# A language-model layer with mixture of experts: a new order of every engine's work in the attention loop, with the causal mask added by array quadrants

## The diff under test

In the loop, every engine's program gets another order. TensorE runs a step as: scores (first two groups); turns of back's last two groups of probabilities; mid's values; back's first half of weighed values; chosen's output projection; the turns of front and early; scores (last two groups); back's second half of weighed values; turns of mid's first two groups; front's queries and keys; the turn of the weighed values; early's projection; the turn of the attention rows; early's router part. The causal mask, added by two products of 128 x 128 with 512 columns, becomes four products of 64 x 64 with 512 columns, and `causal` gets a second copy with its row halves swapped. ScalarE and VectorE are reordered to suit. GpSimd splits the normalised row one step later, ahead of the copy of `base`. The weight setup at the start moves into the first step, and most of the first expert's preparation into the last.

```diff
 # TensorE, scores(at, two)
-                wait(eng, exp_sb, 2 * at.i + two)
-                wait(eng, dif_sb, 2 * at.i + two)
-                for q in (2 * two, 2 * two + 1):
-                    eng.matmul(S[q % 2][:, :], identb[:, :], causal[:, :], start=True, stop=False, skip_group_check=True)
+                waits_apart(eng, (const_q, 7), (exp_sb, 2 * at.i + two), (dif_sb, 2 * at.i + two))
+                for c in range(2):
+                    for r in range(2):
+                        rows, half = slice(r * HP, (r + 1) * HP), slice(c * HP, (c + 1) * HP)
+                        eng.matmul(S[r][half, :], identb[rows, rows], causal[rows, r ^ c, :], start=True, stop=False,
+                                   skip_group_check=True)
 # GpSimd, step: pow of front, counts of past, then
                 if ahead is not None:
                     gather(ahead)
+                if past is not None:
+                    waits_apart(eng, (hashed, 5), (x2_sb, past.i + 1), (x2_out[past.u], 16 * past.k))
+                    eng.tensor_copy(x_parts[:, past.u, 0:D], x2[:, past.u, :]).then_inc(x_hi, 1)
+                    waits_apart(eng, (hashed, 5), (x_hi, past.i + 1))
+                    eng.tensor_tensor(x_parts[:, past.u, D:2 * D], x2[:, past.u, :], x_parts[:, past.u, 0:D],
+                                      ALU.subtract).then_inc(x_lo, 1)
                 if mid is not None:
...
                     eng.tensor_copy(base[:, mid.u, :], new_base[:, :]).then_inc(base_sb, 1)
...
-                if chosen is not None:
-                    waits_apart(eng, (hashed, 5), (x2_sb, chosen.i + 1), (x2_out[chosen.u], 16 * chosen.k))
-                    eng.tensor_copy(x_parts[:, chosen.u, 0:D], x2[:, chosen.u, :]).then_inc(x_hi, 1)
...
-                if tail is not None and tail >= 5:
...
-                    for n in range(2 * (tail - 5), 2 * (tail - 5) + 2):
+                if tail == 7:
...
+                    for n in range(PIECES):
                         second_weights(0, early_expert[0], n)
 # ScalarE, step: probs_move(back, 2), exps(mid, 0), probs_move(back, 3), y_t, emb_t, then
+                    if isinstance(early.i, int) and early.i == 0:
+                        setup()
+                if mid is not None:
...
+                    eng.copy(v_one[:, mid.u, :].rearrange("p (h x) -> p h x", x=ROWS)[:, :, 0:HD],
+                             VB[:, 0:D].rearrange("p (h e) -> p h e", e=HD)).then_inc(v_sb, 1)
+                if front is not None:
+                    eng.wait_ge(f_r1, front.i + 1)
+                    wait(eng, base_sb, front.i)
+                    eng.activation(new_base[:, 0:D], VB[:, D:2 * D], ACT.Identity, bias=nmF[:, 0:1],
+                                   scale=aF[:, 0:1]).then_inc(sum_sb, 1)
+                if back is not None:
+                    eng.wait_ge(av_ps, 2 * back.i + 2)
+                    wait(eng, row_ps, back.i)
+                    eng.copy(av_row[:, :], AV[:, :]).then_inc(av_sb, 1)
+                if past is not None:
+                    eng.wait_ge(c_sub, past.i + 1)
+                    eng.activation(sorted_x, sorted_x, ACT.Exp, scale=1 / X_SCALE, accum_out=exp_sum).then_inc(c_exp, 1)
+                if mid is not None:
+                    exps(mid, 2)
...
+                    eng.copy(q_t[:, front.u].rearrange("p a b -> p (a b)"), FB[:, 0:2 * P]).then_inc(q_sb, 1)
                 if mid is not None:
                     probs_move(mid, 0)
                     probs_move(mid, 1)
...
 # VectorE, step: after the scores' maxima 2 and 3 and their difference
+                if past is not None and tail != 7:
+                    weights_of(past)          # waits for c_exp and x_lo
+                if chosen is not None:
+                    eng.wait_ge(o_pow, chosen.i + 1)
+                    eng.tensor_scalar(nmO[:, 0:1], rO[:, 0:1], mvO[:, 0:1], -1.0, ALU.mult, ALU.mult).then_inc(o_nm, 1)
                 if back is not None:
                     rows = AV[:, :].rearrange("p (h x) -> p h x", x=ROWS)
...
                 if front is not None:
                     keys(front)
```

More of the change, by code:

```diff
@@ L36 @@
 NEG = -1e30
+HP = P // 2
 QUARTERS, QH = 4, 4
@@ L510, in _ @@
                               pattern=[[-1, P]], channel_multiplier=1).then_inc(const_q, 1)
-            eng.affine_select(out=causal[:, :], in_=causal[:, :], compare_op=ALU.is_ge, fill=NEG, base=0,
+            eng.affine_select(out=causal[:, 0, :], in_=causal[:, 0, :], compare_op=ALU.is_ge, fill=NEG, base=0,
                               pattern=[[0, QH], [-1, P]], channel_multiplier=1).then_inc(const_q, 1)
@@ L519, in _ @@
                               pattern=[[-HD, 8]], channel_multiplier=1).then_inc(const_q, 1)
-            eng.wait_ge(const_q, 4)
+            for r in range(2):
+                eng.wait_ge(const_q, 4 + r)
+                rows = causal[r * HP:(r + 1) * HP, 1, :]
+                eng.affine_select(out=rows, in_=rows, compare_op=ALU.is_ge, fill=NEG, base=(1 - r) * HP,
+                                  pattern=[[0, QH], [-1, P]], channel_multiplier=1).then_inc(const_q, 1)
+            eng.wait_ge(const_q, 6)
             eng.affine_select(out=headmask[:, :], in_=headmask[:, :], compare_op=ALU.is_ge, fill=0.0, base=HD - 1,
@@ L656, in _ @@
         def _(eng):
-            eng.wait_ge(const_q, 5)
+            eng.wait_ge(const_q, 7)
             eng.wait_ge(const_v, N_CONST)
[L659 to L678, removed]
-                for c in range(KC):
-                    mm = eng.transpose(S[0][:, (m * KC + c) * P:(m * KC + c + 1) * P], wo_s[:, c, m * P:(m + 1) * P], ident[:, :])
@@ L693, in _, with setup @@
-            mm.then_inc(r_fold, 1)
-            eng.wait_ge(r_put, 2)
+            eng.wait_ge(ld_proj, 32)
+            def setup():
+                for c in range(KC):
+                    eng.wait_ge(p_mid, 1)
+                    mm = eng.transpose(AV[:, c * RANK:(c + 1) * RANK], centred[:, c * P:(c + 1) * P], ident[0:RANK, 0:RANK])
+                mm.then_inc(p_turned, 1)
+                eng.wait_ge(ld_att, N_ATT)
+                eng.wait_ge(r_mean, 1)
+                for c in range(KC):
+                    mm = eng.matmul(PT[0][:, 0:EXPERTS], mean_of, rw_s[:, c, 0:EXPERTS], start=(c == 0), stop=(c == KC - 1))
+                mm.then_inc(r_mean_ps, 1)
+                for m in range(KC):
+                    for c in range(KC):
+                        mm = eng.transpose(S[0][:, (m * KC + c) * P:(m * KC + c + 1) * P], wo_s[:, c, m * P:(m + 1) * P], ident[:, :])
+                mm.then_inc(r_turned, 1)
+                for m in range(KC):
+                    mm = eng.transpose(S[1][:, m * P:(m + 1) * P], proj_s[:, m * P:(m + 1) * P], ident[:, :])
+                mm.then_inc(r_turned, 1)
+                eng.wait_ge(p_scaled, 2 * KC)
+                for c in range(KC):
+                    mm = eng.matmul(FB[0:ZN, :], centred_t[:, c, :], wqk_s[:, c, :], start=(c == 0), stop=(c == KC - 1))
+                mm.then_inc(fold_ps, 1)
+                for c in range(KC):
+                    mm = eng.matmul(OB[0:ZN, 0:D], centred_t[:, c, :], wv_s[:, c, :], start=(c == 0), stop=(c == KC - 1))
+                mm.then_inc(fold_ps, 1)
+                eng.wait_ge(r_flat, 2)
+                eng.wait_ge(r_centred, 1)
+                for n in range(KC + 1):
+                    for m in range(KC):
+                        turned_w = wo_t[:, m, n * P:(n + 1) * P] if n < KC else proj_t[:, m, :]
+                        mm = eng.matmul(PT[1][:, n * EXPERTS:(n + 1) * EXPERTS], turned_w, centred_r[:, m, :], start=(m == 0),
+                                        stop=(m == KC - 1))
+                mm.then_inc(r_fold, 1)
+                eng.wait_ge(fold_sb, 3)
+                eng.wait_ge(r_put, 2)
@@ L724, in weigh_values @@
                     eng.wait_ge(v_sb, at.i + 1)
-                    wait(eng, attn_sb, at.i)
+                    eng.wait_ge(attnT_sb, at.i + 3)
                 for h in range(8 * two, 8 * two + 8):
@@ L745, in step @@
                 if back is not None:
-                    weigh_values(back, 1)
+                    probs_turn(back, 2)
+                    probs_turn(back, 3)
+                if mid is not None:
+                    if front is not None:
+                        eng.wait_ge(f_bn, front.i + 1)
+                    wait(eng, sum_sb, mid.i + 1)
+                    wait(eng, v_sb, mid.i)
+                    eng.matmul(VB[:, 0:D], y_t[0:ZN, :], zv_s[:, :], start=True, stop=True).then_inc(v_ps, 1)
+                if back is not None:
+                    weigh_values(back, 0)
                 if chosen is not None:
@@ L752, in step @@
                     mm.then_inc(o_ps, 1)
[L753 to L764, removed]
                 if front is not None:
@@ L775, in step @@
                 if mid is not None:
-                    probs_turn(mid, 1)
[L777 to L783, removed]
+                    scores(mid, 1)
```

(160 more changed lines are left out.)

84 lines of the change are left out of this document (27 added, 57 removed).

## The computation

```python
def reference(x, ...):                      # x: 32 sequences of 128 tokens
    e1, e2 = weight[(x * 31 + 7) % 16384], weight[(x * 131 + 13) % 16384]     # rank 64
    h = 0.5 * (e1 @ proj + e2 @ proj)                                         # 32 x 128 x 256
    # attention: 16 heads of 16, causal
    n = layernorm(h)
    y = layernorm(n, ln_w, ln_b)
    q, k, v = y @ wq, y @ wk, y @ wv
    scores = q @ k.T / 4 + causal           # -inf above the diagonal
    attn = softmax(scores) @ v
    h = h + attn @ wo + n
    # mixture: 8 experts, inner width 704, the best 2 for each token
    t = layernorm(h)
    top_w, top_idx = top_k(softmax(t @ router_w.T), 2)
    y = sum over the two experts of top_w * ((silu(t @ gate) * (t @ up)) @ down)
    return h + y
```

## Baseline

| what | value |
|---|---|
| time, median of 3 runs | 890.93 us |
| time of the profiled execution | 890.64 us |
| its span in the trace | 888.9 us |
| TensorE matmul busy, whole span | 786.0 us (88%) |
| VectorE / ScalarE / GpSimd busy | 654.1 / 552.8 / 484.4 us |
| 200 to 300 us (loop): TensorE / VectorE / ScalarE / GpSimd busy | 95.25 / 81.93 / 68.53 / 53.05 us |
| 400 to 420 us: TensorE / VectorE / ScalarE / GpSimd busy | 3.05 / 13.18 / 8.60 / 13.27 us |
| 460 to 889 us (expert tiles): TensorE busy | 413.11 of 429 us |
| one step of the loop, start of L1364 to the next (202.90 and 213.69 us) | 10.8 us |
| in that step, ScalarE: copy of av_row (L1012), router's exponential with its sum (L1006), exponentials (L947, four), query copy (L1048) | 0.60, 0.21 + 0.19, 1.14, 0.41 us |
| in that step, VectorE: keys (L1274) | 0.69 us, at 211.11 us |
| in that step, TensorE: a pair of mask products (L703) | 0.59 us |

### Its profile

One profiled execution on the slowest core, in us unless ns is written; L12 is line 12 of the kernel. 1 busy time (PEld: TensorE's weight loads), 2 busy tenths in 40 slices (PEclk: granted clock), 3 DMA queues, 4 the chain that ended last, 5 costly groups with the idle time before them and its releaser, 6 DMA issues. The chain is left out here.

```text
span 888.9 us, 29899 instructions
## 1 busy us (share of the span) xinstructions
PE 786.0 (88%) x9293; PEld 659.0 (74%) x9294; DVE 654.1 (74%) x1877; ACT 552.8 (62%) x1328; POOL 484.4 (54%) x672
## 2 busy tenths in 40 slices
PE   3799999999999999851359999999999999999995
PEld 2566666666666676640259989999899999999994
DVE  2358888888888888966968878889787766666663
ACT  1256666666666666643257877778778655555552
POOL 3335555555555555315637767767677745554443
PEclk9599999999999999975579999999999999999998
DMA  6304884111111110000002332322322333222332
GB/s 177 101 14 117 230 234 130 30 30 30 30 30 30 30 35 27 26 24 30 1 22 41 51 47 38 47 41 41 47 39 46 50 51 47 43 42 45 47 48 24
DMA packets 48932, 49.14 MB, mean 55 GB/s; under 512 B 14736, under 2 KB 43408, under 8 KB 48880
## 3 DMA queue, kind: packets, MB, share of 16 engines
q0 software_dynamic: 15680, 20.80, 15.1%
q1 hardware_dynamic: 33200, 27.69, 10.8%
HBM read 30.60 MB, written 17.86 MB: 55 GB/s over the span
## 5 line engine op out<-in xcount | busy, mean ns | idle before, releaser
L875 PE MATMUL bank<-region,gu_all 128*128 128x128 f16 x4686 | 277.6, 219 | 5.8 <-DVE region L1457 3.2
L875 PEld LDWEIGHTS bank<-region,gu_all 128*128 x4686 | 268.1, 97 | 13.3 <-issue 9.4
L627 POOL DMA_INDIRECT out_hidden<-region,row_idx x71 | 119.3, 1681 | 76.0 <-DVE region L1487 45.3
L899 PE MATMUL bank<-down_all,region 128*128 x1207 | 144.0, 273 | 3.5 <-DVE region L1469 2.6
L1457 DVE SCALAR_TENSOR_TENSOR region<-bank,tile_gain,region 128x384 f32<-128x384 f32 x142 | 86.5, 615 | 64.0 <-ACT region L1105 49.6
L899 PEld LDWEIGHTS bank<-down_all,region 128*128 128x128 f16 x1207 | 115.2, 98 | 17.1 <-issue 4.7
L1102 ACT ACTIVATE region<-bank,tile_gain 128x384 f32<-128x384 f32 (+1 forms) x142 | 74.6, 525 | 79.5 <-PE bank L875 75.4
L947 ACT ACTIVATE region<-bank,region 128x128 f32<-128x128 f32 x256 | 73.2, 369 | 58.1 <-DVE region L1184 58.1
L1184 DVE TENSOR_REDUCE region<-bank 128x4 f32<-128x512 f32 x128 | 82.4, 685 | 35.7 <-PE bank L707 35.6
L616 POOL DMA_INDIRECT region<-normed_tokens,tok_idx x71 | 71.1, 1001 | 59.2 <-DVE tok_idx L1482 18.9
L717 PE MATMUL bank<-ident,region 128*128 128x128 f32 x512 | 75.8, 283 | 23.9 <-ACT region L947 23.9
(11 more groups left out here) (226 smaller groups left out, 1449.7 us busy)
## 6 DMA issues: line engine op xcount, KB each, us to landing
gu_all<-in_gate_up SPq DMA_DIRECT2D x16, 352.0 KB
normed_tokens<-x_row SPq DMA_DIRECT2D x32, 129.0 KB, 2.4
gu_all<-in_gate_up SPq DMA_DIRECT2D x16, 256.0 KB
down_all<-in_down SPq DMA_DIRECT2D x8, 512.0 KB
out_hidden<-hidden SPq DMA_DIRECT2D x32, 128.0 KB, 2.3
region<-normed_tokens,tok_idx POOLq DMA_INDIRECT x71, 2.9
out_hidden<-region,row_idx POOLq DMA_INDIRECT x71
region<-in_emb,gathered_idx POOLq DMA_INDIRECT x64, 2.6
```

The source lines that it names most:

```text
L627: eng.indirect_dma_start(out=out, out_offset=bass.IndirectOffsetOnAxis(ap=row_idx[:, at.u:at.u + 1], axis=0), in_=y_s[:, at.u, :], in_offs ...
L875: mm = eng.matmul(out, parts[c][w_part], xe_t[:, at.u, (x_part * KC + c) * P:(x_part * KC + c + 1) * P], start=(c == 0 and x_part + w_part ...
L899: mm = eng.matmul(bank[6][:, 0:D], h_part[:, half, c * P:(c + 1) * P], parts[c][w_part], start=(half == 0 and c == 0 and h_part is h_hi an ...
```

## Measured

Change in run time: +1.9%.

The changed kernel takes 907.2 us, the median of 4 runs (901.74 to 910.84), against 889.79 us before (4 runs, 887.67 to 893.43): a ratio of 1.0186, 95% interval 1.0116 to 1.0256, 17.4 us slower. The profiled execution took 901.74 us, with a span of 899.9 us. It is the shortest of the four, so the spans of the two profiled executions differ by 11.0 us and the medians by 17.4; the other three have a lower mean granted clock of TensorE (0.924 to 0.937 against 0.940).

What follows compares the result with a forecast made beforehand. TensorE paced the 10.8 us steps before; the lengthened ring was to set 12.4 us. 42 us lost over some 26 steps, less about 12 at the end and 3 in setup, gave about 27 us slower: 917 us, range 899 to 934.

Steps and rivals of the forecast that it cites:

- the ring: Once a loop step through VectorE, GpSimd and ScalarE: lengthened by the change to 12.4 us, 1.6 us above 10.8.
- The loss in the loop: Attention loop: some 26 steps have both a gather and a split, 42 us lost.
- the gain outside it: Outside the loop: about 12 us back at the end and about 3 us from the weight setup.
- The GpSimd part: From VectorE's last statistics to the end of the copy of base: 5.17 us, plus 1.22 us for the split.
- ScalarE's part: In the ring: 0.65 us to new_base's end, 1.00 for av_row and router's exponential, 1.55 for exponentials and query copy.
- VectorE's work behind the keys: In the ring, from the keys to the next last statistics instruction: 2.1 us.
- The step before: Attention loop of the kernel before: 10.8 us a step, paced by TensorE.
- The end: After the loop: the last choice, ready at 402.84 us, counted only at 415.08 us; the change gives back about 12 us.
- The weight setup: At the start, now overlapped with the first sequence: a gain of about 3 us.
- TensorE's savings alone: Loop step, from cheaper masks and a wait removed: alone they would give about 10 us.
- each pair of masks: TensorE's mask products in a step, moved to quadrants: 0.2 us less for each of two pairs.
- a wait that goes: TensorE in a step: the 0.5 us wait before the first probability turns goes.

Runs made afterwards that it cites:

- the kernel of 10.88 us: The changed kernel with GpSimd's split of the normalised row put behind the copy of base, all else as changed: 885.57 us, ratio to before 0.9953.
- the kernel with a step of 10.86 us: The changed kernel with new_base behind the exponentials and GpSimd's power for the output norm right behind the copy of base: 878.36 us, ratio to before 0.9859.

## Looking back

### Why the prediction was right, and which terms were off

**The main cause.** The change lengthens a ring of waits that goes once a step through four links: VectorE's last statistics instruction, GpSimd's gathers and copy of base, ScalarE's new_base and what stands behind it, VectorE's keys. GpSimd's split of the normalised row, moved ahead of the copy of base, puts about 1.2 us into it, and ScalarE's new order, with the copy of av_row and the router's exponential behind new_base, some 0.4 us more. The ring then takes 11.65 us, against a mean step of 11.03 us before. In the changed kernel with the split put behind the copy and nothing else altered, the step fell to 10.88 us and the kernel from 907.2 to 885.57 us; with ScalarE's new_base moved behind the exponentials instead, it came to the same step and 884.2 us. Neither part does it alone: the kernel before with only the split moved took 891.62 against 889.65 us, at 11.26 us a step, and the changed kernel without the split in that place is the one of 885.57 us.

**The direction and the mechanism** were right: slower, by the ring, with 917 us forecast in a range of 899 to 934 and 907.2 us measured. That the number came so near is in part luck. The loss in the loop was forecast 23 us too large and the gain outside it 6 us too large, and the two errors pull against each other. The changed kernel's other runs, at a lower granted clock, which the prediction did not have, put the median 5.5 us above the 901.74 us of the profiled execution.

**The prediction added the ring up to 12.4 us, and it measured 11.64.** The GpSimd part was nearly exact: from the end of the statistics to the end of the copy of base 6.39 us forecast, 6.34 measured. ScalarE's part was added up from whole durations, while the trace shows instructions of one engine starting about 0.1 us before the one before them ends: av_row and the exponential cost 0.68 us, not 1.00, and the four exponentials and the query copy 1.30, not 1.55. VectorE's work behind the keys took 1.85 us, not 2.1: the mask of the chosen experts, 0.53 us beside GpSimd's split in the kernel before, takes 0.17 us now that GpSimd rests there.

**The step before was taken as 10.8 us from one pair of instructions.** The steps alternate between 10.8 and 11.3 us, and the mean is 11.03 us. So the loss is 0.6 us a step, not 1.6, about 16 us in 26 steps. Five steps of the profiled execution that ran partly at TensorE's lower clock lost 0.7 us more each. In all its loop lost 19.0 us, not the 42 forecast.

**The end was to give back 12 us and gave 4.8.** The last choice of experts is counted by GpSimd, and that count stood behind the first expert's weights; this wait did go (12.4 to 0.7 us from choice to count). The step that failed is that the moved work was taken as free behind the count: it runs beside VectorE's routing, and from the count to the first one-hot of the sort the time went from 6.6 to 13.5 us. With GpSimd's share of that work cut to 8 columns of each piece it was 6.5 us, and VectorE's shift of the counts took 0.17 us instead of 1.26. The Trainium skill's page "SBUF — State Buffer", section "Who interferes with whom", says that a VectorE instruction with two SBUF inputs contends with a GpSimd instruction that reads SBUF, and that one in a two-port mode, which tensor_scalar can enter, contends with GpSimd: the second to issue waits until the first has finished. By the same section of the Trainium skill's page, trn2's tensor_reduce never contends. The trace agrees as far as it goes: tensor_tensor and tensor_scalar instructions on SBUF take 1.25 to 2.15 us beside GpSimd's 1.5 us ones, while a tensor_reduce among them takes 0.22 us. In which mode the tensor_scalar ones ran, no trace shows.

**The weight setup, moved into the first step, was to give about 3 us** and gave 3.9: the first scores begin at 26.78 instead of 30.68 us.

**That TensorE's savings alone would give a step of about 10 us was wrong.** The prediction took 0.2 us off for each pair of masks and 0.5 us for a wait that goes. With the long ring cut, a step takes 10.86 to 10.88 us, only 0.15 to 0.17 us below the mean before. The quadrants do what was expected of them, 0.34 instead of 0.52 us from the mask to the scores, but with the old mask put back into the kernel of 10.88 us a step grows by 0.20 us, not 0.36. In the new order TensorE's weight load waits 0.45 us for VectorE's attention rows, and its mask products 0.22 us for the keys, in the trace of the kernel with a step of 10.86 us. That the savings went into these two waits is an inference; no run takes them away.

### What to carry to other kernels

In a pipeline written by hand, look for the ring that goes once a step through several engines, and add it up for the new order, even where the engine that is busiest is another one: an instruction moved ahead of a hand-over costs its whole duration once the ring has no room left. Take the step as a mean over many, add up instructions of one engine by their starts and not by their durations, and don't stop at the ring that is cut, since the next one may lie only a few tenths of a microsecond below. Work that is moved off a path should be looked at for what runs beside it in its new place.

### What the runs showed of the hardware

TensorE's granted clock fell in the middle of the loop of the changed kernel, which it did not do before, where it was 1.00 from 100 to 380 us. In the changed kernel's trace (stretch, length, then PE, PEld, DVE, ACT and POOL busy with instructions, granted clock, DMA share, GB/s):

```profile
193.50:195.00 1.50, 1.50 (x9) 1.42 (x8) 1.09 (x4) 0.25 (x1) 0.90 (x3) 0.57 0.00 0
195.00:197.00 2.00, 2.00 (x21) 1.22 (x19) 1.42 (x4) 1.87 (x6) 1.15 (x3) 0.50 0.00 0
197.00:199.00 2.00, 2.00 (x20) 1.19 (x14) 0.41 (x1) 0.28 (x2) 1.64 (x3) 0.97 0.09 16
```

From about 193.5 to 197 us the clock is at the lower of its two levels (1.2 GHz). Steps with such a stretch take about 12.35 us instead of 11.65; there are five among the 25 steps from 76 to 370 us. In the run in which GpSimd makes almost none of the first expert's low halves, whose loop is the same, nine of the 25 steps from 74 to 373 us are that long and one takes 13.9 us, which makes up most of the 5.4 us by which its loop ended later. In the step before the stretch shown, TensorE had waited 0.42 us for ScalarE's av_row, 0.38 us for the attention rows and 0.49 us for the keys. The other steps have like waits, and why some lose the clock and others don't, no run shows. In the two kernels with the ring cut (the split behind the copy of base; new_base behind the exponentials) the clock was 1.00 from 100 to 340 us. So the longer ring came with a cost by the clock as well, of a different size in each execution.
